# Graph-attention kernel: probabilities split with queries on partitions, turned by DMA, multiplied in 64x64 corners

## The chip, the cores and the metric

The kernel runs on one core of one Trainium2 chip. The metric is the device time of one execution in microseconds (us). Three runs of the kernel before gave 1467.03, 1469.03 and 1470.42 us, so the median is 1469.03 us.

## What is computed

128 graphs of 64 nodes and 384 features pass through two residual blocks. Stage 0 is a masked 12-head attention inside each graph; two further rounds of a one-head graph layer follow (stages E and F). Of stage 0 only this matters here:

```python
scores = jnp.einsum('bhqd,bhkd->bhqk', q, k) / jnp.sqrt(HD)
scores = scores + beta * adj_e
scores = jnp.where(adj_e > 0, scores, -9000000000000000.0)
probs = jax.nn.softmax(scores, axis=-1)
out = jnp.einsum('bhqk,bhkd->bhqd', probs, v)
```

Products are made to nearly float32 accuracy from float16 halves: each operand is split into `hi` (its float16 rounding) and `lo` (the rest), and a product is three matmuls, lo by hi, hi by lo and hi by hi.

## The kernel before

A unit is four graphs, as two tiles (`t`) of 128 nodes with two graphs (`g`) each; 32 units pass. One iteration of the loop works on three units at once: stage 0 of unit i (`u0`), stage E of unit i-1 (`uE`) and stage F of unit i-2 (`uF`). Each engine runs its own list of instructions in order, written out by hand in a function `body(i)` per engine, and engines meet only through semaphores. `FILLS` lists the order in which TensorE fills the eight PSUM banks; `wait_bank` makes TensorE wait until the last reader of a bank's former content is done.

The names used below, in the order of one iteration on TensorE: `QK` and `V` are the projections; `TE`, `TF` transposes of normalised activations; `UE`, `UF` similarities; `S` the attention scores (`scores`); `DF` (k = 0 to 5) the three dense products of stage F for tile 0 and tile 1 (`weigh`), with `AF`, the transpose of the attention matrix, between them; `P` the transposes of the exponentials `s` (`flip_probabilities`, L456); `TA` the transposes of the next unit's input `x_ln`; `DE` the dense products of stage E, with the products `CF` (`context`, L425) and the transpose `AE` between its tiles; `O` the product of probabilities and values (`attend`, L467); `CE` the last product of stage E.

For the scores, VectorE adds the mask and takes the row maximum (`score_sums`, L939 and L945), GpSimd subtracts it (`subtract_max`, L742), ScalarE takes the exponential in place (`exp_scores`, L588), TensorE turns it (L456), ScalarE copies the turned values to `px` hi (L661) and VectorE forms `px` lo (L1035). `px` holds, for each head, a 128x128 block whose two off-diagonal 64x64 corners stay zero from the start, since queries of one graph never see keys of the other. So copies of 64 partitions fill it, and `attend` multiplies whole 128x128 blocks.

For stages E and F every dense product is drained by VectorE (`weigh_full`, L917: `d_full`, and `c_E` or `c_F` for k = 1 and 4), copied by ScalarE (`weigh_hi`, L565) and completed by GpSimd (`weigh_lo`, L735); GpSimd's `mask` (L751) makes the two masked copies of the attention matrix from what ScalarE (`flip_hi`, L583) and VectorE (`flip_lo`, L922) left. `CF` and `CE` wait for all of these.

## Time and profile before

| | before |
|---|---|
| median of three runs | 1469.03 us |
| the profiled execution's own time | 1462.13 us |
| its span, first to last instruction | 1460.4 us |
| TensorE busy | 92% of the span |
| VectorE busy | 90% |
| GpSimd busy | 59% |
| ScalarE busy | 52% |
| mean granted TensorE clock | 0.984 |

An engine's busy share is the time in which it executes something; the profile models the ends of matmuls, so that a busy TensorE need not be at its peak rate, and the distance between starts tells more than the duration of one matmul. One iteration lasts 43.43 us in the middle of the run: the first `QK` matmul starts at 650.93 us, and that of the next iteration at 694.36 us. In the rows, PE is TensorE, PEld its weight loads, DVE VectorE, ACT ScalarE, POOL GpSimd and SPq the queue of SyncE; L12 is line 12 of the kernel.

### The profile page before, as it was taken

How to read it: one execution, taken by the hardware profiler on the slowest of the kernel's cores; microseconds unless marked ns; L12 is line 12 of the kernel's file. 1: busy time of each engine (PE TensorE's matmuls, PEld its weight loads, DVE VectorE, ACT ScalarE, POOL GpSimd, SP SyncE). 2: the span in 40 equal slices, each digit the busy share in tenths (PEclk: the TensorE clock that was granted, in tenths of full speed). 3: DMA queues.
4: the chain of work that ended last, by engine and by line, in shares of the span. 5: the costliest groups of instructions: out<-in, count | busy, mean ns of one | idle time of the engine just before them, and what ended most of it. 6: DMA issues, size and time to landing. Idle time of an engine off the chain costs nothing.

```text
span 1460.4 us, 38529 instructions
## 1 busy us (share of the span) xinstructions
PE 1339.5 (92%) x13376; PEld 945.9 (65%) x13376; DVE 1315.3 (90%) x3198; ACT 762.4 (52%) x1692; POOL 867.6 (59%) x1013
## 2 busy tenths in 40 slices
PE   4699999999999999999999999999999999999984
PEld 3576666666666666666676666666666667666652
DVE  5779999999999999999999999999999999999965
ACT  4555546545545545545554654654554554554431
POOL 3546666556665555666555666555666655666553
PEclk9799999999999999999999999999999999999987
DMA  7221122221112221112222112222111222111200
GB/s 237 62 63 45 49 64 72 72 61 54 40 61 72 72 61 55 38 61 72 72 65 64 46 43 69 72 72 61 44 50 61 72 72 61 54 40 52 59 35 33
DMA packets 174992, 91.43 MB, mean 63 GB/s; under 512 B 138480, under 2 KB 166512, under 8 KB 174832
## 3 DMA queue, kind: packets, MB, share of 16 engines
q1 hardware_dynamic: 174960, 91.00, 21.4%
q8 instruction: 20, 0.33, 0.1%
q14 instruction: 12, 0.10, 0.0%
HBM read 40.64 MB, written 12.58 MB: 36 GB/s over the span
## 4 chain that ended last, share of the span: by engine, by line
DVE 30%; issue 21%; POOL 18%; PE 14%; ACT 14%; DVEq 1%; DMA 1%; SPq 1%; POOLq 1%; ACTq 0%
POOL d_half L735 6%; ACT px_hi L661 5%; POOL a_masked L751 5%; DVE s L939 4%; DVE stats L838 4%; PE bank L383 3%; PE bank L425 3%; POOL hT_F L761 3%; DVE d_full L917 3%; PE bank L445 3%; PE bank L396 3%; DVE s_max L945 2%; DVE den_F L880 2%; DVE c_F L917 2%; ACT k_hi L596 2%
## 5 line engine op out<-in xcount | busy, mean ns | idle before, releaser
L383 PE MATMUL bank<-w_hi,hT_E 128*128 128x384 f16 x1152 | 297.4, 327 | 18.7 <-DVE px_lo L1035 16.7
L383 PE MATMUL bank<-w_hi,hT_F 128*128 128x384 f16 x1152 | 292.5, 327 | 0.0
L735 POOL TENSOR_TENSOR d_half<-d_full,d_half 128x384 f16<-128x384 f32 x256 | 234.2, 926 | 87.7 <-ACT d_half L565 87.0
L565 ACT CAST d_half<-d_full 128x384 f16<-128x384 f32 x256 | 127.8, 512 | 233.4 <-DVE d_full L917 229.2
L373 PE MATMUL bank<-hT_A,w_hi 128*128 128x256 f16 x1152 | 194.9, 276 | 0.0
L383 PE MATMUL bank<-w_lo,hT_F 128*128 128x384 f16 x576 | 188.4, 327 | 0.0
L383 PE MATMUL bank<-w_lo,hT_E 128*128 128x384 f16 x576 | 188.2, 327 | 0.0
L383 PEld LDWEIGHTS bank<-w_hi,hT_E 128*128 128x128 f16 x1152 | 112.8, 98 | 106.3 <-DVE px_lo L1035 28.3
L742 POOL TENSOR_TENSOR s<-s,s_max 128x768 f32<-128x768 f32 x64 | 94.2, 1472 | 123.7 <-DVE s_max L945 123.7
L373 PE MATMUL bank<-hT_A,w_lo 128*128 128x256 f16 x576 | 159.3, 277 | 6.3 <-POOL hT_A L789 6.3
L425 PE MATMUL bank<-d_half,a_masked 128*128 128x384 f16 x768 | 140.7, 326 | 21.5 <-POOL d_half L735 18.2
L383 PEld LDWEIGHTS bank<-w_hi,hT_F 128*128 128x128 f16 x1152 | 113.1, 98 | 71.0 <-issue 1.0
L588 ACT ACTIVATE s<-s 128x768 f32<-128x768 f32 x64 | 53.9, 843 | 198.2 <-POOL s L742 198.2
L1035 DVE TENSOR_TENSOR px_lo<-bank,px_hi 64x384 f16<-64x384 f32 x256 | 141.9, 554 | 7.8 <-ACT px_hi L661 0.7
L917 DVE TENSOR_TENSOR d_full<-bank,bias_rows 128x384 f32<-128x384 f32 x256 | 139.9, 547 | 7.3 <-PE bank L383 4.2
L761 POOL TENSOR_TENSOR hT_F<-hT_full,hT_F 128x256 f16<-128x256 f32 x96 | 66.2, 690 | 129.8 <-ACT hT_F L626 129.7
L373 PEld LDWEIGHTS bank<-hT_A,w_hi 128*128 128x128 f16 x1152 | 114.3, 99 | 16.2
L661 ACT CAST px_hi<-bank 64x384 f16<-64x384 f32 x256 | 120.8, 472 | 5.5
L425 PEld LDWEIGHTS bank<-d_half,a_masked 128*128 128x128 f16 x768 | 70.0, 97 | 75.7 <-POOL d_half L735 27.4
L596 ACT ACTIVATE q_both<-bank,param_cols 128x256 f16<-128x256 f32 x96 | 41.4, 465 | 135.0 <-PE bank L373 135.0
L383 PE MATMUL bank<-w_hi,hT_A 128*128 128x384 f16 x384 | 98.8, 326 | 0.0
L789 POOL TENSOR_TENSOR hT_A<-hT_full,hT_A 128x512 f16<-128x512 f32 x64 | 57.4, 918 | 56.8 <-ACT hT_A L671 56.8
(147 smaller groups left out, 3440.8 us busy)
## 6 DMA issues: line engine op xcount, KB each, us to landing
x_ln<-x SPq DMA_DIRECT2D x32, 384.0 KB, 3.1
x_res<-x SPq DMA_DIRECT2D x32, 384.0 KB, 3.1
qx_both<-q_both SPq DMA_DIRECT2D x128, 96.0 KB, 2.3
x_mid<-x_res SPq DMA_DIRECT2D x32, 384.0 KB, 2.7
x_old<-x_mid SPq DMA_DIRECT2D x32, 384.0 KB, 2.9
out<-c_F SPq DMA_DIRECT2D x32, 384.0 KB, 2.5
adj<-adj SPq DMA_DIRECT2D x64, 64.0 KB, 2.4
adj_E<-adj SPq DMA_DIRECT2D x32, 64.0 KB, 2.8
```

Source lines behind the costliest of these rows:

```text
L373: last = nc.tensor.matmul(out_ap, wh[:, w, c, m * P:(m + 1) * P], h_[:, c, hh, node0:node0 + nodes], start=(n == 0), stop=(n == 3 * C - 1))
L383: last = nc.tensor.matmul(out_ap, h_[:, c, hh, t * P:(t + 1) * P], wh[:, w, c, :], start=(n == 0), stop=(n == 3 * C - 1))
L425: last = nc.tensor.matmul(ps(g, t)[:, 0:D], a_masked[:, side, ah, t, :], d_half[:, t, side, dh, :], start=(n == 0), stop=(n == 5))
L565: nc.scalar.copy(d_half[:, t, side, 0, :], d_full[:, side, :])\
L596: nc.scalar.activation(dst[:, m % C, :], ps("QK", b)[:, part * UN:(part + 1) * UN], ACT.Identity, bias=param_cols[:, m // C, m % C:m % C + ...
L661: nc.scalar.copy(px[0][own, t, 2 * BP * b:2 * BP * (b + 1), g, :], ps("P", n)[own, 0:BP * P].rearrange("p (h q) -> p h q", q=N))\
L735: nc.gpsimd.tensor_tensor(d_half[:, t, side, 1, :], d_full[:, side, :], d_half[:, t, side, 0, :], ALU.subtract)\
L742: nc.gpsimd.tensor_tensor(rows_of, rows_of, s_max[:, t, :].unsqueeze(2).to_broadcast([P, PAIRS * G, N]), ALU.subtract).then_inc(sem["s_sub ...
L751: nc.gpsimd.tensor_tensor(a_masked[:, side, :, :, :].rearrange("p x t i -> p (x t) i"), src, m[:, :].unsqueeze(1).to_broadcast([P, 2 * T, ...
L761: nc.gpsimd.tensor_tensor(hT["F"][:, c, 1, :], hT_full[:, c, :], hT["F"][:, c, 0, :], ALU.subtract).then_inc(sem["tF_lo"], 1)
L917: nc.vector.tensor_tensor(dst, ps(g, 3 * t + which)[:, 0:D], bias_rows[:, 3 * r + which, :], ALU.add)\
L1035: nc.vector.tensor_tensor(px[1][at], ps("P", n)[own, 0:BP * P].rearrange("p (h q) -> p h q", q=N), px[0][at], ALU.subtract).then_inc(sem[" ...
```

## The change

ScalarE now takes the exponential twice from the same scores: once straight into float16 (`p_nat` hi) and once in place. GpSimd forms `p_nat` lo from the two. SyncE then starts one DMA transpose for each tile, which turns both halves at once from `p_nat` into `pT` (12 blocks of 128x128 float16 each, 384 KB). TensorE no longer turns the probabilities, and neither ScalarE nor VectorE drains them. `attend` multiplies only the two diagonal 64x64 corners, one matmul of 64 rows by 64 columns for each, in place of one of 128x128, and goes over both tiles at once, so that neighbouring matmuls write different banks. The four bank places of `P` stay empty. The weights that landed in `px` at the start land in `p_nat` and `pT`, and two clears of `px` are gone. The core of the diff:

```diff
-    + [("P", k) for k in range(4)] + [("TA", 0), ("TA", 1)]
+    + 4 * [None] + [("TA", 0), ("TA", 1)]
...
-        px = [sb(f"px_{n}", [P, T, H, G, N], F16) for n in ("hi", "lo")]
+        p_nat = sb("p_nat", [P, T, 2, PAIRS, P], F16)
+        pT = sb("pT", [P, T, 2, PAIRS, P], F16)
...
+                if live(i):
+                    if live(i - 1):
+                        sp.wait_ge(filled["O"], nth("O", i - 1, 1))
+                    for t in range(T):
+                        sp.wait_ge(sem["p_hi"], due("p_hi", i, t + 1))
+                        sp.wait_ge(sem["p_lo"], due("p_lo", i, t + 1))
+                        sp.nop(nofuse=True)
+                        sp.dma_start_transpose(pT[:, t, :, :, :].rearrange("p x a k -> p (x a) k"),
+                                               p_nat[:, t, :, :, :].rearrange("p x a k -> p (x a k)"))\
+                          .then_inc(sem["p_turned"], 16)
...
             def attend(i, u):
                 pe.wait_ge(sem["v_lo"], due("v_lo", u))
-                for t in range(T):
-                    wait_bank(pe, i, "O", t)
-                    pe.wait_ge(sem["p_lo"], due("p_lo", u, 4 * (t + 1)))
+                wait_bank(pe, i, "O", 0)
+                wait_bank(pe, i, "O", 1)
+                pe.wait_ge(sem["p_turned"], due("p_turned", u))
+                pe.nop(nofuse=True)
+                for first in range(2):
                     for h in range(H):
                         for n, (ph, vh) in enumerate(((1, 0), (0, 1), (0, 0))):
-                            last = nc.tensor.matmul(ps("O", t)[:, h * VC:(h + 1) * VC],
-                                                    px[ph][:, t, h, :, :].rearrange("p g q -> p (g q)"),
-                                                    v_half[vh][:, t, h, :], start=(n == 0), stop=(n == 2))
-                    last.then_inc(filled["O"], 1)
+                            for g in range(G):
+                                t = (first + g) % 2
+                                own = slice(g * N, (g + 1) * N)
+                                last = nc.tensor.matmul(ps("O", t)[own, h * VC:(h + 1) * VC],
+                                                        pT[own, t, ph, h // 2, (h % 2) * N:(h % 2 + 1) * N],
+                                                        v_half[vh][own, t, h, :], start=(n == 0), stop=(n == 2))
+                                if (first, h, n) == (1, H - 1, 2):
+                                    last.then_inc(filled["O"], 1)
...
             def exp_scores(u, t):
                 act.wait_ge(sem["s_sub"], due("s_sub", u, t + 1))
+                if live(u - 1):
+                    act.wait_ge(sem["p_turned"], due("p_turned", u - 1, 16 * (t + 1)))
+                nc.scalar.activation(p_nat[:, t, 0, :, :], s[:, t, :, :], ACT.Exp).then_inc(sem["p_hi"], 1)
                 nc.scalar.activation(s[:, t, :, :], s[:, t, :, :], ACT.Exp).then_inc(sem["exp0"], 1)
...
+            def probabilities_lo(u, t):
+                pool.wait_ge(sem["p_hi"], due("p_hi", u, t + 1))
+                pool.wait_ge(sem["exp0"], due("exp0", u, t + 1))
...
+                nc.gpsimd.tensor_tensor(p_nat[:, t, 1, :, :], s[:, t, :, :], p_nat[:, t, 0, :, :], ALU.subtract)\
+                    .then_inc(sem["p_lo"], 1)
...
+                if live(u0):
+                    probabilities_lo(u0, 0)
                 if live(uF):
                     weigh_lo("F", uF, 0)
+                if live(u0):
+                    probabilities_lo(u0, 1)
+                if live(uF):
                     mask("F", uF)
                     weigh_lo("F", uF, 1)
...
-                if live(u0):
-                    for n in range(2 * T):
-                        t, b = n // 2, n % 2
-                        dve.wait_ge(sem["p_hi"], due("p_hi", u0, 2 * n + 2))
-                        for g in range(G):
-                            own = slice(g * N, (g + 1) * N)
-                            at = (own, t, slice(2 * BP * b, 2 * BP * (b + 1)), g)
-                            nc.vector.tensor_tensor(px[1][at], ps("P", n)[own, 0:BP * P].rearrange("p (h q) -> p h q", q=N),
-                                                    px[0][at], ALU.subtract).then_inc(sem["p_lo"], 1)
```

The order of ScalarE in the loop, from the two exponentials to `flip_hi` of stage F and the first copy of `weigh_hi`, before:

```order
L588 ACTIVATE s<-s 128x768 [waits s_sub] x2
L583 CAST a_half<-bank 128x256 [waits filled_AF]
L564 ISA
L565 CAST d_half<-d_full 128x384 [waits d_fullF]
```

and now:

```order
L602 ISA [waits s_sub]
L603 ACTIVATE p_nat<-s 128x768 [waits p_turned]
L604 ACTIVATE s<-s 128x768
L602 REGISTER_ALU [waits s_sub]
L603 ACTIVATE p_nat<-s 128x768 [waits p_turned]
L604 ACTIVATE s<-s 128x768
L596 CAST a_half<-bank 128x256 [waits filled_AF]
```

Two more exponentials stand ahead of `a_half`, and the eight copies to `px` that stood further down are gone.

The order of GpSimd in the loop, from the norm of the next unit to the second tile of stage F, before:

```order
L722 TENSOR_TENSOR shift<-neg_mean,rstd 128x2 [waits rstd0,neg_mean0]
L734 ISA
L735 TENSOR_TENSOR d_half<-d_full,d_half 128x384 [waits d_hiF]
L734 REGISTER_ALU
L735 TENSOR_TENSOR d_half<-d_full,d_half 128x384 [waits d_hiF]
L751 TENSOR_TENSOR a_masked<-a_half,later 128x512 [waits a_hiF,a_loF]
```

and now:

```order
L726 TENSOR_TENSOR shift<-neg_mean,rstd 128x2 [waits rstd0,neg_mean0]
L753 ISA [waits exp0,p_hi]
L754 TENSOR_TENSOR p_nat<-s,p_nat 128x768 [waits p_turned]
L738 ISA
L739 TENSOR_TENSOR d_half<-d_full,d_half 128x384 [waits d_hiF]
L738 REGISTER_ALU
L739 TENSOR_TENSOR d_half<-d_full,d_half 128x384 [waits d_hiF]
L753 REGISTER_ALU [waits exp0,p_hi]
L754 TENSOR_TENSOR p_nat<-s,p_nat 128x768 [waits p_turned]
L763 TENSOR_TENSOR a_masked<-a_half,later 128x512 [waits a_hiF,a_loF]
```

The two subtractions for `p_nat` lo stand ahead of and between the steps on which `CF` waits.

The order of TensorE where the probabilities were turned, before:

```order
L242 REGISTER_ALU [waits exp0]
L456 MATMUL bank<-ident,s 128x128 [waits d_fullF]
L456 MATMUL bank<-ident,s 128x128 x2
L456 MATMUL bank<-ident,s 128x128 [waits hsF]
L456 MATMUL bank<-ident,s 128x128 x2
L513 ISA
L242 REGISTER_ALU [waits z0]
L365 MATMUL bank<-ident,x_ln 128x128 [waits d_fullF]
L365 MATMUL bank<-ident,x_ln 128x128 x3
L365 MATMUL bank<-ident,x_ln 128x128 [waits d_fullF]
L365 MATMUL bank<-ident,x_ln 128x128
L383 MATMUL bank<-w_hi,hT_E 128x384 [waits hsF]
```

and now:

```order
L400 MATMUL bank<-w_hi,hT_F 128x384
L526 ISA
L249 REGISTER_ALU [waits z0]
L382 MATMUL bank<-ident,x_ln 128x128 [waits d_fullF]
L382 MATMUL bank<-ident,x_ln 128x128 x3
L382 MATMUL bank<-ident,x_ln 128x128 [waits d_fullF]
L382 MATMUL bank<-ident,x_ln 128x128
L400 MATMUL bank<-w_hi,hT_E 128x384 [waits hsF]
```

`TA` follows `DF` directly. The first matmul of `DE` waits, now as before, for `hsF`, the second `c_F` that VectorE writes at L917.

## Rows read from the trace of the kernel before

**Rows 1.** Who waited for whom, VectorE: total us, times, longest us.

```profile
DVE c_E L931 <- PE bank L425: 26.5, 34, 1.7
```

**Rows 2.** Who waited for whom, TensorE.

```profile
PE bank L383 <- DVE px_lo L1035: 16.7, 30, 0.6
```

**Rows 3.** VectorE in one iteration: start us, us, what, and idle before it.

```profile
671.50 1.01 DVE L838 BATCH_NORM_STATS2 stats<-x_ln 128x6 f32<-128x384 f32 x2
...
674.54 0.41 DVE L922 TENSOR_TENSOR a_half<-bank,a_half 128x256 f16<-128x256 f32 x1
...
677.36 0.54 DVE L917 TENSOR_TENSOR c_F<-bank,bias_rows 128x384 f32<-128x384 f32 x1
...
680.42 4.65 DVE L1035 TENSOR_TENSOR px_lo<-bank,px_hi 64x384 f16<-64x384 f32 x8
...
694.56 0.61 DVE L931 SCALAR_TENSOR_TENSOR c_E<-c_E,diag_E,bank 128x384 f32<-128x384 f32 x1 [0.79 <-PE bank L425]
```

**Rows 4.** ScalarE in the same iteration.

```profile
673.16 0.84 ACT L588 ACTIVATE s<-s 128x768 f32<-128x768 f32 x1 [3.31 <-POOL s L742]
674.03 0.37 ACT L583 CAST a_half<-bank 128x256 f16<-128x256 f32 x1
...
675.13 1.31 ACT L548 ACTIVATE x_ln<-x_ln,shift,rstd 128x384 f32<-128x384 f32 x2
```

**Rows 5.** GpSimd in the same iteration.

```profile
674.06 0.20 POOL L722 TENSOR_TENSOR shift<-neg_mean,rstd 128x2 f32<-128x2 f32 x1
674.89 1.79 POOL L735 TENSOR_TENSOR d_half<-d_full,d_half 128x384 f16<-128x384 f32 x2 [0.64 <-ACT d_half L565]
676.65 1.35 POOL L751 TENSOR_TENSOR a_masked<-a_half,later 128x512 f16<-128x512 f16 x1
...
679.07 1.89 POOL L735 TENSOR_TENSOR d_half<-d_full,d_half 128x384 f16<-128x384 f32 x2
680.92 1.80 POOL L782 TENSOR_TENSOR x_res<-x_res,param_rows 128x768 f32<-128x768 f32 x1
...
688.09 1.16 POOL L751 TENSOR_TENSOR a_masked<-a_half,later 128x512 f16<-128x512 f16 x1
```

**Rows 6.** TensorE: first rows of QK, P, DE, CF, DE's second tile, O, CE's second tile.

```profile
650.93 0.27 PE L373 MATMUL bank<-hT_A,w_lo 128*128 128x256 f16 x1
...
675.31 1.47 PE L456 MATMUL bank<-ident,s 128*128 128x128 f32 x12
...
677.96 0.34 PE L383 MATMUL bank<-w_hi,hT_E 128*128 128x384 f16 x1
...
683.09 2.11 PE L425 MATMUL bank<-d_half,a_masked 128*128 128x384 f16 x12
...
685.41 0.33 PE L383 MATMUL bank<-w_hi,hT_E 128*128 128x384 f16 x1
...
689.79 0.18 PE L467 MATMUL bank<-v_hi,px_lo 128*128 128x33 f16 x1
...
693.38 1.15 PE L425 MATMUL bank<-d_half,a_masked 128*128 128x384 f16 x6 [0.63 <-POOL d_half L735]
```

**Rows 7.** Stretch of the 72 matmuls of O in the iteration before: us, busy (count), clock.

```profile
646.37:648.18 1.81, 1.81 (x73) 1.81 (x72) 1.81 (x4) 0.51 (x1) 0.70 (x2) 1.00 0.00 0
```

**Rows 8.** Weight loads by shape, float16 and float32: busy us, mean ns.

```profile
L467 PEld LDWEIGHTS bank<-v_hi,px_lo 128*128 128x128 f16 x768 | 59.5, 96 | 5.2 <-issue 1.8 <-DVE px_lo L1035 1.4
...
L456 PEld LDWEIGHTS bank<-ident,s 128*128 128x128 f32 x384 | 45.9, 146 | 15.0 <-ACT s L588 12.4
```

**Rows 9.** The four DMAs to qx of one iteration as SyncE's queue issued them.

```profile
656.98 2.76 SPq L313 DMA_DIRECT2D qx_both<-q_both  x4
```

**Rows 10.** The page's DMA issues: KB each, median us from issue to landing.

```profile
qx_both<-q_both SPq DMA_DIRECT2D x128, 96.0 KB, 2.3
```

**Rows 11.** ScalarE's exponentials and VectorE's first step after O, first iteration.

```profile
40.33 1.56 ACT L588 ACTIVATE s<-s 128x768 f32<-128x768 f32 x2
...
49.93 0.23 DVE L1055 RECIPROCAL o_rsum<-bank 128x12 f32<-128x12 f32 x1 [1.29 <-POOL hT_A L789]
```

More of the change, by code:

```diff
@@ L75 @@
 PER = {}
-for _g, _k in FILLS:
-    PER[_g] = PER.get(_g, 0) + 1
-LAG = {"QK": 0, "V": 0, "S": 0, "P": 0, "O": 0, "TA": -1,
+for _fill in FILLS:
+    if _fill:
+        PER[_fill[0]] = PER.get(_fill[0], 0) + 1
+LAG = {"QK": 0, "V": 0, "S": 0, "O": 0, "TA": -1,
        "TE": 1, "UE": 1, "DE": 1, "AE": 1, "CE": 1,
@@ L87, in banks @@
     for fill in FILLS:
-        if fill[0] == "AF":
+        if fill is None:
+            n += 1
+        elif fill[0] == "AF":
             out[fill] = (n + 4) % 8
@@ L448, in scores @@
                         last.then_inc(filled["S"], 1)
-            def flip_probabilities(i, u):
-                for t in range(T):
-                    pe.wait_ge(sem["exp0"], due("exp0", u, t + 1))
-                    for b in range(2):
-                        wait_bank(pe, i, "P", 2 * t + b)
-                        for pp in range(BP):
-                            last = nc.tensor.transpose(ps("P", 2 * t + b)[:, pp * P:(pp + 1) * P],
-                                                       s[:, t, BP * b + pp, :], ident[:, :])
-                        last.then_inc(filled["P"], 1)
             def attend(i, u):
                 pe.wait_ge(sem["v_lo"], due("v_lo", u))
-                for t in range(T):
-                    wait_bank(pe, i, "O", t)
-                    pe.wait_ge(sem["p_lo"], due("p_lo", u, 4 * (t + 1)))
+                wait_bank(pe, i, "O", 0)
[3 more added lines that the diff above has]
+                for first in range(2):
                     for h in range(H):
                         for n, (ph, vh) in enumerate(((1, 0), (0, 1), (0, 0))):
-                            last = nc.tensor.matmul(ps("O", t)[:, h * VC:(h + 1) * VC],
-                                                    px[ph][:, t, h, :, :].rearrange("p g q -> p (g q)"),
-                                                    v_half[vh][:, t, h, :], start=(n == 0), stop=(n == 2))
-                    last.then_inc(filled["O"], 1)
+                            for g in range(G):
[6 more added lines that the diff above has]
+                                    last.then_inc(filled["O"], 1)
             def body(i):
@@ L707, in zero_fill @@
                 for half in range(2):
-                    nc.gpsimd.memset(qx[half].rearrange("p a b c -> p (a b c)").bitcast(F32), 0.0)
-                for half in range(2):
-                    last = nc.gpsimd.memset(px[half][:, :, :, :, :].rearrange("p t h g q -> p (t h g q)").bitcast(F32),
-                                            0.0)
+                    last = nc.gpsimd.memset(qx[half].rearrange("p a b c -> p (a b c)").bitcast(F32), 0.0)
                 last.then_inc(zeroed, 1)
@@ L935, in score_sums @@
             def score_sums(u, t):
+                if live(u - 1):
+                    dve.wait_ge(sem["p_lo"], due("p_lo", u - 1, t + 1))
                 for b in range(2):
@@ L1027, in body @@
                     diagonal("E", uE)
-                if live(u0):
-                    for n in range(2 * T):
-                        t, b = n // 2, n % 2
-                        dve.wait_ge(sem["p_hi"], due("p_hi", u0, 2 * n + 2))
-                        for g in range(G):
-                            own = slice(g * N, (g + 1) * N)
-                            at = (own, t, slice(2 * BP * b, 2 * BP * (b + 1)), g)
-                            nc.vector.tensor_tensor(px[1][at], ps("P", n)[own, 0:BP * P].rearrange("p (h q) -> p h q", q=N),
-                                                    px[0][at], ALU.subtract).then_inc(sem["p_lo"], 1)
                 if live(uE):
```

25 lines of the change are left out of this document (11 added, 14 removed).

## The prediction

> **What bounds the kernel now.** I read the shares of the engines first (table above): TensorE 92% busy, VectorE 90%, so either could set the time. The views of who waited for whom tell them apart. VectorE has one wait that recurs in every iteration, 0.8 us for the last matmuls of `CE` [rows 1]; all else in its list stands back to back. TensorE waits in 30 iterations for VectorE's `px` lo [rows 2], and in each for GpSimd's last `d_half` ahead of `CE`'s second tile [rows 6]. So the time now is a loop: `CE` ends, VectorE works through its list to the drain of `DE`'s second tile, ScalarE and GpSimd finish that half, `CE` of the next iteration ends. It takes 43.43 us, from 650.93 to 694.36 us [rows 6]. To cost the change I follow this one iteration in the timeline of each engine.
>
> **What is removed.** VectorE loses the eight subtractions, 4.65 us at 680.42 [rows 3]. If the loop stayed as it is and everything else kept up, 30 iterations with all three stages would give 140 us. But an in-order list gains only what stands behind the gap. What stands ahead of it, from `CE`'s end to the second row maximum that ends just before 671.50 [rows 3], is untouched: it is dense, and it starts when the last `CE` matmul ends. So I must follow the chain from 671.50 on and see where TensorE meets it. TensorE also loses its 12 transposes, 1.3 us at 675.31 [rows 6]; ScalarE loses eight copies behind `DF`, for which nothing on the new chain waits.
>
> **What is added, in the order of the chain.**
>
> *ScalarE.* The exponential of the second tile starts at 673.16 and takes 0.84 us; `a_half` follows at 674.03 and ends at 674.40 [rows 4]. The second exponential of the tile costs 0.7 to 0.84 us (same shape, neighbours overlap a little); I take 0.8. The first tile's extra one lies in the 3.31 us of idle time ahead [rows 4]. So `a_half` ends at 675.20. VectorE's `a_half` lo stood at 674.54, 0.14 us after it was ready [rows 3]; now it starts at 675.25, 0.7 later. Behind it VectorE is dense to the second `c_F` at 677.36 [rows 3], which goes to 678.06. TensorE's first `DE` matmul waits for that (`hsF`), as it did at 677.96 [rows 6], and goes to 678.66. `x_ln` is normalised in two steps, 1.31 us from 675.13 [rows 4], so up to 677.2 now, and `TA` ends before 678.0: not the limit. The gap left by `P` is thus not used: TensorE idles in it.
>
> *TensorE from there.* `DE`'s tile is 4.38 us (685.41 to 689.79); `CF` and `AE` are 2.32 (683.09 to 685.41); each tile of `CE` is 0.98 (693.38 to 694.36) [rows 6]. The two waits for `px` lo and for `d_half` fall away if their causes keep up. 678.66 + 4.38 + 2.32 + 4.38 = 689.7 is when `O` starts, nearly as before (689.79), and with a for `O`'s own length the next `QK` starts at 689.7 + a + 2.0 = 691.7 + a. It was 694.36, so the change is a - 2.7 us per iteration.
>
> *The corners.* Before, 72 pairs of weight load and matmul take 1.81 us, 25.1 ns each [rows 7]. Now there are 144, each with 64 columns of weights and the same 33 columns moving. Nothing in the trace starts closer together than these 25 ns, so without overlap between corners a is 144 x 25.1 = 3.6 us at least. Whether the load gets slower no row shows. The nearest is float32, whose 128 columns take 146 ns where float16 takes 96 [rows 8]: 50 ns more, half of it for 64 columns, so at most 35 ns a corner if the float16 load lies inside the 25 ns and shrinks: 5.0 us. The widest bound is the spacing of `P`'s transposes, 12 in 1.3 us [rows 6], 109 ns for 128 columns, 55 for 64: 7.9 us. The lower bound is two corners side by side in the time of one pair: 1.8 us. I take 3.6, since the moving side is unchanged and the weights are fewer, and 0.2 for changing the shape at both ends: a = 3.8.
>
> The Trainium skill speaks against this in "TensorEngine Tiling (Array Packing)", section "Restrictions and Gotchas": tiling by columns turns fast weight load off; with the load of columns divided by 1.2 GHz from "TensorE: Matmul & The Clock Gate", section "LDWEIGHTS (loading the stationary operand)", a corner would be an estimated 53 ns and a 7.7 us. The 25.1 ns of the row are for loads of 128 columns, so they show nothing against it.
>
> *GpSimd.* Each subtraction has 768 elements: between 1.5 and 1.8 us, as two `d_half` (1.79) and the sum of `x_res` (1.80) [rows 5]; I take 1.6. Its list runs on from the end of `shift`, 674.26: lo of tile 0 to 675.9, `d_half` (1.76) to 677.6, lo of tile 1 to 679.2, masks (2.42, from 676.65 to 679.07) to 681.7, `d_half` (1.85) to 683.5 [rows 5]. `CF` wants the masks at 683.0 and the last `d_half` at 684.0: hidden, by 0.5 us at the narrowest. Then `x_res` 1.8, `hT_A` 1.8, `d_half` 1.8, masks 2.3, `d_half` 1.85: 693.1. `CE`'s second tile can't start before, so the next `QK` not before 694.1, whatever a is. That is a floor at 0.3 us under the iteration of now.
>
> *DMA.* The transposes start at about 675.9 and 679.3 and must land by 689.7. No row shows one. The nearest moves the same bytes inside SBUF: four DMAs of 96 KB, issued over 2.76 us, the last landing 2.3 us after its issue, some 4.4 us for 384 KB [rows 9, 10]. Two behind each other end at 684.7, 5 us in time; they may take 6.9 each. On SyncE's queue only the load of `x_ln` stands behind them, which has an iteration's time.
>
> The Trainium skill, "VectorE: DVE Perf Modes", section "The three transpose paths", has 1309 ns for one 128x128 block by DMA. Twelve blocks one after another would be an estimated 15.7 us, two transposes 31 us, and `O` would start 18 us late in each iteration.
>
> *Filling.* In the first iteration no `DE` hides the path. The exponentials end at 41.9 us, VectorE takes `O` at 49.93 [rows 11]: 8.1 us. Now two more exponentials 1.6, lo 1.6, DMA 4.4 and `O` 3.8 make 11.4. With the clears saved I put 3 us (0 to 6).
>
> **Sum.** 30 x (3.8 - 2.7) + 3 = 36 us on the profiled execution's 1462.1, which is 1498; that execution lies 6.9 under the median of 1469.0, so 1505 against the median.
>
> **The rivals.**
>
> *Corners side by side.* Neighbouring corners use other rows, columns and banks; if their loads and matmuls overlap, a is near 2.0, TensorE would reach 693.7 and GpSimd's floor of 694.1 holds: -0.3 x 30 + 3 = -6, **1463**. This is the side on which the kernel gets faster; it decides below a = 2.7, 18 ns a corner. For it: a weight load lasts 96 ns [rows 8] and yet pairs follow each other in 25, so much overlaps already. Against it: no spacing under 25 ns is seen. The Trainium skill, "TensorE: Matmul & The Clock Gate", section "Measured speedup vs the span model", has matmuls in different corners start some 4 ns apart; no run here shows that yet.
>
> *Slow corners.* Loads without overlap at 35 to 55 ns a corner: a of 5.2 to 8.1, 30 x 2.5 + 3 = 78 to 165 us more, **1547 to 1634**.
>
> *Late transposes.* If the X-bar path cuts the bytes finer than the 128-byte runs of `qx`, a transpose may take twice the row, 8.8 us: landing at 693.5, 3.8 late, 30 x (1.1 + 3.8) + 3 = 150, **1619**. Beyond 6.9 us each it decides.
>
> *VectorE's relief counts in full.* It would need the part ahead of 671.50 to start sooner; it starts at `CE`'s end, so I give it 3%, at about **1400**.
>
> **How the numbers follow.** My forecast (corners at 25 to 35 ns, 1495 to 1547) has 0.5, side by side 0.22, slow corners 0.13, late transposes 0.12, full relief 0.03. The time is that of the likeliest, 1505. From 1455 to 1580 the range holds the first two and the near part of slow corners, 0.78; the forecast's own range is 1495 to 1547. Faster or slower count from 0.2%, 3 us, which is about what a measurement here can tell. Faster: full relief and most of side by side, 0.22; same: 0.06; slower: 0.72.
>
> **What would show it.** In the profile after, the spacing of `O`'s matmuls gives a. Right is: about 0.7 us later `a_half`; TensorE idle ahead of `DE`, released by VectorE's `c_F`; no wait of `DE` or `CE` for `px`; VectorE idle some 3 us in the second half and down to about 80% busy; `O` starting without a wait for a DMA. Wrong is: a wait of `O` for `pT`, a wait of `CF` for `d_half`, or an iteration of under 43 us, which would mean that `CE` or the scores come sooner than I think.

## The result, and the profile after

| | before | after |
|---|---|---|
| median on one chip | 1468.8 us | 1493.7 us |
| span of the profiled execution | 1460.4 us | 1491.4 us |
| granted clock, mean | 0.984 | 0.961 |
| iteration with all three stages (27 of them) | 43.43 us | 44.3 us (43.4 to 45.1) |

The change makes the kernel slower: 1.0176 of before by the means of four runs each, 95% interval 1.0154 to 1.0198. The forecast was 1505 us. I measured iterations from one `stats<-x_ln` of VectorE to the next, for the 27 of them that lie between 155 and 1352 us.

The page after, its first part: busy time, share of the span and instructions of each engine.

```profile
PE 1332.3 (89%) x15296; PEld 933.6 (63%) x15296; DVE 1158.9 (78%) x2942; ACT 688.3 (46%) x1500; POOL 982.6 (66%) x1075
```

VectorE went from 90% to 78% busy, so it was relieved, and the kernel is slower all the same. Who waited for whom on TensorE after the change (total us, times, longest):

```profile
PE bank L382 <- ACT x_ln L561: 84.0, 32, 11.0
PE bank L413 <- POOL hT_F L773: 25.9, 32, 3.3
PE bank L382 <- DVE d_full L934: 8.7, 24, 0.5
...
PE bank L481 <- DMA pT<-p_nat: 3.5, 1, 3.5
```

The wait for `px` lo [rows 2] is gone. In its place TensorE waits in each iteration for ScalarE's `x_ln`, about 1.9 us, and the wait for `hT_F` has grown to 25.9 us from the 11.5 of this row of before:

```profile
PE bank L396 <- POOL hT_F L761: 11.5, 32, 3.3
```

`O` waits for a transpose only once, in the first iteration. VectorE's timeline of one iteration, to be laid beside [rows 3] (start us, us, idle before in brackets):

```profile
686.78 1.01 DVE L855 BATCH_NORM_STATS2 stats<-x_ln 128x6 f32<-128x384 f32 x2
...
690.54 0.42 DVE L939 TENSOR_TENSOR a_half<-bank,a_half 128x256 f16<-128x256 f32 x1 [0.64 <-ACT a_half L596]
...
691.45 0.60 DVE L897 SCALAR_TENSOR_TENSOR den_E<-esum_E,easum_E 128x2 f32<-128x2 f32 x1
...
693.58 0.54 DVE L934 TENSOR_TENSOR c_F<-bank,bias_rows 128x384 f32<-128x384 f32 x1
...
698.00 0.56 DVE L934 TENSOR_TENSOR d_full<-bank,bias_rows 128x384 f32<-128x384 f32 x1 [1.68 <-POOL d_half L739]
```

`a_half` lo starts 3.76 us behind the statistics; before it was 3.04 [rows 3]. VectorE now idles for it, and later for GpSimd's `d_half`. ScalarE in the same iteration, beside [rows 4]:

```profile
688.53 0.84 ACT L603 ACTIVATE p_nat<-s 128x768 f16<-128x768 f32 x1 [2.57 <-POOL s L746]
689.28 0.83 ACT L604 ACTIVATE s<-s 128x768 f32<-128x768 f32 x1
690.13 0.37 ACT L596 CAST a_half<-bank 128x256 f16<-128x256 f32 x1
690.40 0.93 ACT L578 CAST d_half<-d_full 128x384 f16<-128x384 f32 x2
691.23 1.30 ACT L561 ACTIVATE x_ln<-x_ln,shift,rstd 128x384 f32<-128x384 f32 x2
```

The added exponential is the row at 688.53: all behind it is late, `x_ln` too. TensorE there, and the window of its `O` in the iteration before (start:end, us, busy and count of PE, PEld, DVE, ACT, POOL, granted clock):

```profile
692.66 0.86 PE L382 MATMUL bank<-ident,x_ln 128*128 128x128 f32 x4 [1.91 <-ACT x_ln L561]
693.71 0.69 PE L382 MATMUL bank<-ident,x_ln 128*128 128x128 f32 x2 [0.19 <-DVE d_full L934]
694.20 0.53 PE L400 MATMUL bank<-w_hi,hT_E 128*128 128x384 f16 x1
```

```profile
661.41:663.81 2.40, 2.40 (x146) 2.37 (x145) 0.56 (x1) 0.51 (x1) 2.40 (x3) 1.00 0.00 0
```

144 corners take 2.40 us, 16.7 ns each, where 72 pairs took 1.81 [rows 7]. Now two windows after, a whole iteration and the next one:

```profile
643.50:687.30 43.80, 40.36 (x480) 28.51 (x478) 35.05 (x93) 21.05 (x46) 30.76 (x34) 1.00 0.31 78
687.30:732.00 44.70, 41.49 (x479) 28.95 (x477) 35.66 (x92) 21.05 (x46) 30.62 (x34) 0.96 0.30 76
```

The same work takes 0.9 us longer in the second, and the granted clock is 0.96 there. It is `DE`'s first tile, behind the gap ahead of `TA`, that pays:

```profile
694.20:699.66 5.46, 5.46 (x28) 3.02 (x28) 3.08 (x7) 2.05 (x6) 5.46 (x6) 0.80 0.71 150
```

A stretch at half clock (1.2 in place of 2.4 GHz) ended inside this window, whose tile took 4.38 us before [rows 6]. Between 155 and 1352 us, 16 such stretches lie after the change and none before it.

So the loss per iteration has two parts. Of the 27 iterations, 11 have no fall of the clock: 3 of them take 43.43 us, as before, and 8 take 43.8, with `hT_F` late (more on it below). The other 16 have a fall: 8 take 44.5 us on the mean and 8, with `hT_F` late, 44.9. So a late `hT_F` costs 0.38 us in 16 of 27 iterations, 0.23 on average, and a fall costs 1.1 us in 16 of 27, 0.65 on average. 27 iterations at 0.88 us are 23.9 us of the 31.0 us between the spans. The four intervals ahead of them are 4.9 us longer in sum, and 2.3 us lie in the iterations that run out.

### The profile page after: what moved, and what is told of

The parts are those of the page before. It is cut to its first block, busy times and chain, and to the rows that moved or that the text cites. A ratio compares the mean times of both kernels' runs of the same rounds, so it can differ in the third digit from the quotient of the medians.

```text
span 1491.4 us, 42100 instructions
## 1 busy us (share of the span) xinstructions
PE 1332.3 (89%) x15296; PEld 933.6 (63%) x15296; DVE 1158.9 (78%) x2942; ACT 688.3 (46%) x1500; POOL 982.6 (66%) x1075
## 3 DMA queue, kind: packets, MB, share of 16 engines
q1 hardware_dynamic: 275312, 116.17, 30.3%
## 4 chain that ended last, share of the span: by engine, by line
PE 35%; DVE 22%; issue 18%; POOL 12%; ACT 10%; DMA 1%; SPq 1%; DVEq 1%; POOLq 0%; ACTq 0%
PE bank L400 21%; POOL s L746 6%; PE bank L481 5%; PE bank L442 4%; DVE c_E L948 2%; DVE stats L855 2%; POOL hT_F L773 2%; PE bank L413 2%; ACT k_hi L612 2%; DVE stats_E L855 2%; PE bank L382 2%; ACT s L604 1%; POOL rstd_E L721 1%; DVE hT_full L1067 1%; DVE d_full L934 1%
## 5 line engine op out<-in xcount | busy, mean ns | idle before, releaser
L400 PE MATMUL bank<-w_hi,hT_E 128*128 128x384 f16 x1152 | 307.8, 342 | 3.6 <-DVE c_F L934 3.2
L739 POOL TENSOR_TENSOR d_half<-d_full,d_half 128x384 f16<-128x384 f32 x256 | 229.7, 916 | 27.4 <-ACT d_half L578 27.3
L400 PE MATMUL bank<-w_lo,hT_E 128*128 128x384 f16 x576 | 196.2, 341 | 0.0
L400 PEld LDWEIGHTS bank<-w_hi,hT_E 128*128 128x128 f16 x1152 | 117.3, 102 | 89.8 <-issue 14.9
L773 POOL TENSOR_TENSOR hT_F<-hT_full,hT_F 128x256 f16<-128x256 f32 x96 | 84.5, 888 | 125.9 <-ACT hT_F L642 125.8
L442 PE MATMUL bank<-d_half,a_masked 128*128 128x384 f16 x768 | 135.9, 326 | 2.5 <-POOL d_half L739 1.3
L603 ACT ACTIVATE p_nat<-s 128x768 f16<-128x768 f32 x64 | 54.0, 843 | 177.6 <-POOL s L746 177.6
L382 PE MATMUL bank<-ident,x_ln 128*128 128x128 f32 x192 | 43.3, 348 | 93.2 <-ACT x_ln L561 84.0
L754 POOL TENSOR_TENSOR p_nat<-s,p_nat 128x768 f16<-128x768 f32 x64 | 111.0, 1735 | 2.9 <-ACT s L604 2.9
L382 PEld LDWEIGHTS bank<-ident,x_ln 128*128 128x128 f32 x192 | 23.9, 164 | 113.2 <-issue 72.5
```

Of the source, the lines that this page charges most:

```text
L382: last = nc.tensor.transpose(ps(g, b)[:, col:col + P], src[:, t, c * P:(c + 1) * P], ident[:, :])
L400: last = nc.tensor.matmul(out_ap, h_[:, c, hh, t * P:(t + 1) * P], wh[:, w, c, :], start=(n == 0), stop=(n == 3 * C - 1))
L442: last = nc.tensor.matmul(ps(g, t)[:, 0:D], a_masked[:, side, ah, t, :], d_half[:, t, side, dh, :], start=(n == 0), stop=(n == 5))
L739: nc.gpsimd.tensor_tensor(d_half[:, t, side, 1, :], d_full[:, side, :], d_half[:, t, side, 0, :], ALU.subtract)\
L754: nc.gpsimd.tensor_tensor(p_nat[:, t, 1, :, :], s[:, t, :, :], p_nat[:, t, 0, :, :], ALU.subtract)\
L773: nc.gpsimd.tensor_tensor(hT["F"][:, c, 1, :], hT_full[:, c, :], hT["F"][:, c, 0, :], ALU.subtract).then_inc(sem["tF_lo"], 1)
```

## The experiments

Ratios are to the kernel before on the same chip, with 95% intervals. The kernel before took 1460.6 to 1461.2 us beside the experiments and 1468.8 beside the kernel after, which was not run again; against 1461 its 1493.7 us would be 1.022. So the ratios below can be set against 1.0176 only to some 0.5%, and where it matters I give the medians in us. Experiments 1 to 4 were run together, then 5 to 8, then 9 to 11, then 12. They stand by question here.

**Do corners overlap, and what do they cost alone?** Experiment 1: the kernel before, whose `O` multiplies the corners out of the `px` that it has, tiles alternating.

```diff
+for first in range(2):
+    for h in range(H):
+        for n, (ph, vh) in enumerate(((1, 0), (0, 1), (0, 0))):
+            for g in range(G):
+                t, own = (first + g) % 2, slice(g * N, (g + 1) * N)
+                matmul(ps("O", t)[own, ...], px[ph][own, t, h, g, :], v_half[vh][own, t, h, :])
```

> The kernel before with one part of the change alone: O is multiplied in 64x64 corners of px, both tiles interleaved as in the changed kernel; everything else (P, the copies on ScalarE and VectorE) stays. Corners overlap: the 144 matmuls take 2.4 us as in the changed kernel, 0.6 more than the 1.81 us of before. Theory 'chain': that 0.6 us stands where TensorE waits 0.8 us for GpSimd's last d_half ahead of CE's second tile, so it is hidden and the time stays within 0.3% of 1469 us. Rival 'the corners make TensorE slower and that is the loss': 0.6 us x 32 = 19 us more, 1488 us.

It took 1.0023 (1.0012 to 1.0034), `O` 2.40 us as after the change, the iterations 43.43 or 43.82 with a mean of 43.72, and the clock never fell. So the corners alone cost next to nothing. Its wait for `hT_F` is 29.2 us, and the iterations of 43.82 are those in which `hT_F` is late (explained at experiment 7). The profiled execution took 1473.07 us, where eight of the ten runs took 1462 to 1466, so the share of such iterations in the others is not known from it.

Experiment 5: the kernel after, one corner of the array at a time.

```diff
-for h in range(H):
-    for n, (ph, vh) in enumerate(...):
-        for g in range(G):
+for g in range(G):
+    for h in range(H):
+        for n, (ph, vh) in enumerate(...):
```

> The changed kernel with O's 144 matmuls in another order: all of one corner, then all of the other, so that neighbours share a corner. Theory 'corners overlap': spacing goes from 16.7 ns back to the 25 ns floor of one stream, O takes 3.6 us in place of 2.4, TensorE's end of the iteration is 1.2 us later and the time grows by 30 x 1.2 = 36 us, ratio to before about 1.042. Rival 'the order plays no part, smaller tiles are just faster': spacing 16.7 ns, ratio 1.018 as the changed kernel.

1.109 (1.1042 to 1.1138), twice what I had expected. Its windows of `O` and of `CE`, both tiles:

```profile
669.96:674.33 4.37, 4.37 (x146) 4.34 (x145) 0.56 (x1) 0.51 (x1) 2.80 (x3) 1.00 0.00 0
674.33:677.97 3.64, 3.64 (x16) 1.74 (x14) 2.10 (x5) 0.00 (x0) 1.95 (x2) 0.53 0.00 0
```

`O` is 30.3 ns a corner, TensorE busy all through at full clock, so the order of the matmuls alone is worth the step to 16.7 ns. In the trace of the kernel after, half of `O`'s matmuls start 2 to 7 ns behind the one before and nearly all others 19 to 36 ns behind: two neighbours do overlap. Neighbours there differ in the corner and in the bank that they write, and in experiment 5 they share both; no run has one without the other, so which of the two counts is not shown. Right behind it the clock falls, and both tiles of `CE` take 3.64 us where they took 1.96. 44 stretches at half clock lie between 155 and 1352 us. The iteration is 48.5 us, 4.2 more than after the change: `O` gives 2.0 of it, and 28 more falls in 27 iterations, at the 1.7 us that this window lost, give 1.8. The remaining 0.4 are not assigned.

**What does the clock cost?** Experiment 2: 12 matmuls of 128x384 into a bank of `DE` that is free there, in the gap ahead of `TA`, which nobody reads.

```diff
+pe.wait_ge(sem["s_sum"], due("s_sum", u0, 3))
+for _ in range(12):
+    matmul(ps("DE", 2)[:, 0:D], w_hi[:, WV, 0, 0:P], w_hi[:, WV, 0, :])
```

> The changed kernel with 12 extra matmuls of 128x384 (1.95 us) in the gap between DF and TA, into the bank that DE's third product overwrites later; they add work that the output does not use. Theory 'clock': the iterations of 44.4 to 45.0 us, which alternate with those of 43.8, come from the granted clock that falls to half for 3.4 us after TensorE's 1.9 us gap; with the gap filled the clock stays at 1.0, all iterations take 43.4 to 43.9 and the time falls by 30 x 0.5 = 15 us to about 1479. Rival 'the long iterations have another cause (DMA, contention of engines)': the time stays at 1494 or grows by what the filler delays TA, up to 1500.

1.0052 (1.0035 to 1.0068), with the added work in it. Every iteration is 43.43 us, and the clock never falls in them. One window, as above:

```profile
643.50:687.30 43.80, 42.77 (x495) 29.89 (x492) 35.77 (x91) 21.05 (x46) 30.02 (x34) 1.00 0.32 80
```

So 25.7 of the 31.0 us between the spans hang on a gap in which nothing was to be done. This is more than the falls: `hT_F` is never late here either (its wait is 12.4 us), so the run gives back both parts of the loss and does not tell them apart. What remains is 5.3 us between the spans at the same iteration as before; 5.0 of them lie in the first three intervals.

**Does the added exponential cost 0.7 us?** Experiment 10: the kernel before, and the second tile's exponential once more, into a buffer that nobody reads.

```diff
 act.wait_ge(sem["s_sub"], due("s_sub", u, t + 1))
+if t == 1:
+    activation(spare, s[:, t, :, :], Exp)
```

> The kernel before with one addition: ScalarE takes the exponential of tile 1's scores once more, to fp16 into a buffer that nobody reads (128x768, 0.84 us by the same operation's row after the change), ahead of the exponential that was there. Nothing else changes. My prediction's term: one exponential more on the way to a_half delays that by 0.8 us, less what slack x_ln's transposes and the P transposes leave there. TensorE reads x_ln behind the 12 P transposes, which wait for px_lo on VectorE; px_lo waits for the exponentials too. Theory A (the chain of ScalarE, VectorE and a_half sets the iteration): it grows by 0.5 to 0.8 us, 43.43 to 43.9 to 44.2, ratio 1.011 to 1.018. Rival: in the kernel before the wait lies elsewhere and the exponential hides behind VectorE's px_lo; within 0.1 us, ratio 1.000 to 1.002. If TensorE's new gap is long enough, the granted clock falls in some iterations as after the change, and the ratio goes above 1.02.

1.0159 (1.0146 to 1.0172): iterations of 44.14, all of them, so +0.71 us for 0.84 us of ScalarE. The clock stayed. TensorE in one of them:

```profile
685.45 0.65 PE L366 MATMUL bank<-ident,x_ln 128*128 128x128 f32 x4 [0.44 <-ACT x_ln L549]
686.38 0.44 PE L366 MATMUL bank<-ident,x_ln 128*128 128x128 f32 x2 [0.28 <-DVE d_full L920]
690.50 0.34 PE L384 MATMUL bank<-w_hi,hT_E 128*128 128x384 f16 x1 [0.56 <-DVE px_lo L1038]
```

Experiment 3: the kernel after, whose high half of tile 1 is no exponential on that path but a copy of it, behind `x_ln`'s normalisation.

```diff
-activation(p_nat[:, t, 0, :, :], s[:, t, :, :], Exp)
+if t == 0: activation(p_nat[:, t, 0, :, :], s[:, t, :, :], Exp)
 ...
     norm_apply("0", i + 1, x_ln, x_ln, "z0")
+    copy(p_nat[:, 1, 0, :, :], s[:, 1, :, :])
```

> The changed kernel with p_nat hi of the second tile made by a copy of s after x_ln has been normalised, in place of the second exponential ahead of a_half. Theory 'chain': a_half, x_ln and d_half come 0.75 us sooner, TensorE's wait ahead of TA falls from 1.9 to 1.2 us, each iteration is 0.7 us shorter and the clock falls less often: 1494 - 30 x 0.7 to 1.2 = 1458 to 1473. Rival 'GpSimd is the bound' (its list from s_sub to CE's d_half is dense): its second lo would start no sooner, nothing gained, 1490 to 1496.

0.9923 (0.9907 to 0.994): this version beats both kernels. Its iterations are 42.84, the clock never falls, and the gap ahead of `TA` is 1.09:

```profile
673.31 0.65 PE L382 MATMUL bank<-ident,x_ln 128*128 128x128 f32 x4 [1.09 <-ACT x_ln L561]
674.31 0.44 PE L382 MATMUL bank<-ident,x_ln 128*128 128x128 f32 x2 [0.35 <-DVE d_full L943]
```

**What is VectorE's relief worth?** Experiment 4: the kernel before without the eight `px` lo subtractions; `px` lo keeps the zeros of the start, so the output lacks the low half of the probabilities.

```diff
-for n in range(2 * T): ... px_lo <- bank - px_hi ...
-pe.wait_ge(sem["p_lo"], due("p_lo", u, 4 * (t + 1)))
+pe.wait_ge(sem["p_hi"], due("p_hi", u, 4 * (t + 1)))
```

> The kernel before without VectorE's eight subtractions that make px lo (px lo stays zero, so the output loses the low half of the probabilities); nothing is put in their place. It measures what the 4.65 us of VectorE are worth alone. Theory 'chain': only what stands behind them moves; DE's third product no longer waits 0.6 us, CE's second tile no longer 0.8, so each iteration falls from 43.4 to about 41.8 us: 1469 - 32 x 1.6 = about 1417. Rival 'VectorE's busy time is the bound': the whole 4.65 us counts, 1469 - 32 x 4.65 = 1320. Second rival 'TensorE is the bound already': under 0.5 us each, over 1453.

0.9648 (0.9632 to 0.9664), iterations of 41.74: of 4.65 us on the busiest engine but one, 1.7 are on the path.

**Why did `hT_F` get slower?** In the groups by line, GpSimd's `hT_F` takes 690 ns before and 888 after (rows of the kernel after):

```profile
L773 POOL TENSOR_TENSOR hT_F<-hT_full,hT_F 128x256 f16<-128x256 f32 x96 | 84.5, 888 | 125.9 <-ACT hT_F L642 125.8
```

A mean hides what happens. The timelines of GpSimd and VectorE, in one iteration of the kernel after:

```profile
675.82 2.44 POOL L773 TENSOR_TENSOR hT_F<-hT_full,hT_F 128x256 f16<-128x256 f32 x2 [0.24 <-ACT hT_F L642]
675.89 1.02 DVE L1002 SCALAR_TENSOR_TENSOR c_F<-c_F,x_old 128x384 f32<-128x384 f32 x2
```

in another iteration of the same execution:

```profile
897.72 0.67 POOL L773 TENSOR_TENSOR hT_F<-hT_full,hT_F 128x256 f16<-128x256 f32 x1 [0.24 <-ACT hT_F L642]
897.79 1.95 DVE L1002 SCALAR_TENSOR_TENSOR c_F<-c_F,x_old 128x384 f32<-128x384 f32 x2
```

and before the change:

```profile
660.91 0.67 POOL L761 TENSOR_TENSOR hT_F<-hT_full,hT_F 128x256 f16<-128x256 f32 x1 [0.24 <-ACT hT_F L626]
660.99 1.95 DVE L983 SCALAR_TENSOR_TENSOR c_F<-c_F,x_old 128x384 f32<-128x384 f32 x2
```

The two engines meet in all three, and one of them is held up: either GpSimd (one `hT_F` of 1.82 us in place of 0.67, the two additions 0.55 each), or VectorE (both additions 1.0 each, `hT_F` 0.67). GpSimd loses 1.15 us, about what both additions take, and TensorE waits for it; VectorE's loss costs the iteration nothing (43.43 us, and 43.45 in experiment 7, where neither is held up). In the kernel before it is VectorE in every iteration with all three stages, after the change GpSimd in 16 of 27. The transposes have no part in it, for experiment 1 has none and has late `hT_F` too.

That one is held up is what the Trainium skill says in "SBUF — State Buffer", section "SBUF: two separate sides": a VectorE operation with two SBUF inputs and a GpSimd one share a pair of ports, and whoever comes second is blocked for the whole instruction. The trace agrees that one stands while the other works. By the recorded starts `hT_F` comes first in both cases, so these starts don't bear out who gets the ports; but they part the cases. In the kernels in which they meet so, the first addition starts 24 to 73 ns behind `hT_F` where GpSimd is held up, and 72 to 86 ns behind where VectorE is. Why the distance differs by these few ns is open.

Experiment 7: the kernel after, with those two additions behind `madd`.

```diff
-if live(uO): c_F <- max(c_F, 0) + x1_old          # ahead of madd and v_lo
 ...
 madd <- adj0 * beta_col + madd
+if live(uO): c_F <- max(c_F, 0) + x1_old
```

> The changed kernel with one step of VectorE moved: the two additions of x_old to c_F stand behind madd, no longer beside GpSimd's three hT_F subtractions. Theory 'VectorE and GpSimd slow each other': hT_F takes 690 ns again in place of 888, TensorE's wait for it falls from 1.1 us to 0.3, the undisturbed iteration from 43.8 to 43.4, ratio about 1.008. Rival 'hT_F is late because ScalarE is late': no change, 1.018.

1.0234 (1.0217 to 1.0251), 1495.4 us against the 1493.7 of the kernel after: a miss. The cause was right: `hT_F` takes 681 ns (row below), its wait is 10.6 us instead of 25.9, and the iterations without a fall of the clock are 43.45. But the clock now falls 20 times in place of 16, and these iterations are 44.5 to 45.0. The falls cost 0.94 us per iteration on average in place of 0.65, which is more than the 0.23 that the late `hT_F` had cost.

```profile
L773 POOL TENSOR_TENSOR hT_F<-hT_full,hT_F 128x256 f16<-128x256 f32 x96 | 65.3, 681 | 129.8 <-ACT hT_F L642 129.7
```

Experiment 6: the kernel after, with `p_nat`'s low halves on VectorE.

```diff
-pool: probabilities_lo(u0, 0); probabilities_lo(u0, 1)
+dve:  probabilities_lo(u0, 0); probabilities_lo(u0, 1)   # behind E's diagonal
```

> The changed kernel with p_nat lo made by VectorE, where px lo stood before, in place of GpSimd. GpSimd loses 3.5 us per iteration. Theory 'chain over ScalarE': x_ln and a_half come no sooner, VectorE's 1.7 us lie in the idle time that it has behind the diagonals; iterations stay at 43.8 and 44.5 to 45, ratio 1.012 to 1.020. Rival 'GpSimd is the bound': 1 us or more less per iteration, ratio under 1.0.

1.0239 (1.0222 to 1.0256), 1496.1 us. VectorE takes 1.89 us for each where GpSimd took 1.74. Both ways the `x_ln` gap is the same (84.6 us in sum), and the clock falls 23 times. So where the low halves are made does not decide.

**Can the order be mended further?** Experiment 8 moved several things at once, experiment 3's step among them: `x_ln`'s statistics and normalisation forward, low halves to VectorE, LayerNorm steps of F and the subtraction of the maximum on GpSimd.

```diff
 act:  norm_apply("0", i + 1, ...) ahead of exp_scores; second_hi behind them
 pool: inverse_root("0", i + 1) ahead of subtract_max; probabilities_lo gone
 dve:  norm_stats("0", i + 1) ahead of the scores; weigh_full("DF", 1) ahead of softmax E
```

> The changed kernel with the chain shortened by moving steps, none left out: x_ln's statistics, root and normalisation stand ahead of the scores; p_nat hi of the second tile is a copy behind d_half; VectorE makes p_nat lo in its idle time; attn_E is formed behind DF's second tile; the first two steps of the output of stage F are done at the end of the iteration before. Theory 'chain': TensorE starts DE about 2 us sooner than before, O is 2.4 us, an iteration takes 40.5 to 41.5 us, 1469 - 30 x 2 to 3 = 1380 to 1410, ratio 0.94 to 0.96. Rival 'TensorE's clock and contention eat it': ratio over 0.98.

1.033 (1.0313 to 1.0348), so theory 'chain' failed. The wait of `TA` for `x_ln` is gone, and three others came, one of them inside `TA`:

```profile
PE bank L382 <- DVE d_full L931: 35.8, 29, 1.3
PE bank L382 <- ACT c_E L561: 33.3, 30, 5.0
PE bank L382 <- ACT z L561: 31.5, 30, 6.1
```

About 0.9 us each for `z` and `c_E`, which TensorE never waited for before in the steady part, and 1.2 for `d_full`, ahead of the last two transposes of `TA`. With so many moves in one I can't say which made which; only that the time went there (iterations of 44.84 to 45.6).

Experiments 9, 11 and 12 went on from experiment 3 in single steps.

```diff
 # 9
-flip_hi("AF"); weigh_hi("F", uF, 0); norm_apply("0", i + 1, ...)
+flip_hi("AF"); norm_apply("0", i + 1, ...); weigh_hi("F", uF, 0)
 # 11 = 9 and, on VectorE
-similarity_softmax_2("E", uE); weigh_full("DF", "F", 1, uF, 1)
+weigh_full("DF", "F", 1, uF, 1); similarity_softmax_2("E", uE)
 # 12 = 3, the step of 11, and
+ScalarE: weigh_hi("F", uF, 0) ahead of flip_hi("AF")
+GpSimd:  weigh_lo("F", uF, 0) ahead of probabilities_lo(u0, 0)
```

> The third experiment's kernel (the second probability half of tile 1 as a copy behind x_ln's normalisation; it took 0.9923 of before, iterations of 42.84 us, x_ln waited for by 1.09 us, then 0.35 us for d_full), and ScalarE now also normalises x_ln ahead of the two d_half conversions, 0.93 us earlier. Theory A: ScalarE's order alone held TensorE there, so the iteration falls by about 0.9 us to 41.9 and the ratio is 0.972. Theory B: in the third experiment's timeline VectorE frees the bank that the last two x_ln transposes write only with a d_full addition that starts at 673.71 and ends at 674.26, and this doesn't move; the wait changes its name from x_ln to d_full and the iteration stays within 0.1 us of 42.84, ratio 0.990 to 0.994. I hold B likelier, 0.7.

1.0177 (1.0163 to 1.0192), 1486.9 us. TensorE in experiment 9, then the step of VectorE two places ahead of `c_F`:

```profile
687.20 0.65 PE L382 MATMUL bank<-ident,x_ln 128*128 128x128 f32 x4 [0.27 <-ACT x_ln L561]
689.27 0.44 PE L382 MATMUL bank<-ident,x_ln 128*128 128x128 f32 x2 [1.41 <-DVE d_full L944]
```

```profile
687.60 1.15 DVE L912 TENSOR_TENSOR attn_E<-ea_E,rden_E 128x256 f32<-128x256 f32 x1
```

Theory B was right in kind: the wait changed its name, 0.27 + 1.41 in place of 1.09 + 0.35. It was wrong in size: the sum is 0.24 longer, since `attn_E` takes 1.15 us in place of 0.90 in experiment 3; it starts 0.05 us behind a `d_half` of GpSimd. `hT_F` was late again (887 ns on the mean), iterations without a fall are 43.1 to 43.5, and the clock fell 16 times.

> The kernel of the run before in this list, and VectorE also adds DF's second tile (d_full, c_F, d_full) ahead of E's softmax (six instructions, 2.2 us), so that the bank is free about 1.5 to 2 us earlier. Theory B: both of TensorE's waits ahead of DE now end earlier, 1.09 + 0.35 us in the third experiment, and the iteration falls by 0.7 to 1.2 us to 41.6 to 42.1, ratio 0.963 to 0.975, and the granted clock stays 1.00. Rival: E's softmax comes 2 us later and the AE transposes wait for it, or VectorE stalls for DF's second tile and everything behind it is late by as much; then 42.8 or more, ratio 0.992 or above.

1.007 (1.0057 to 1.0084), the rival. The clock fell too, 16 times: iterations are 43.08 us without a fall and 44.31 with one. The additions stood earlier in the list and did not start earlier (VectorE):

```profile
645.23 0.56 DVE L944 TENSOR_TENSOR d_full<-bank,bias_rows 128x384 f32<-128x384 f32 x1 [2.08 <-POOL d_half L749]
```

`d_full` has two buffers, and GpSimd had not yet read them, since `p_nat`'s low half of tile 0 stands ahead of it there.

> The third experiment's kernel (0.9923 of before, iterations of 42.84 us, TensorE's gaps ahead of DE 1.09 us for x_ln and 0.35 us for d_full) with three orders changed so that d_full's two buffers come free earlier: GpSimd makes d_half's low half of F's first tile ahead of p_nat's low half of tile 0 (1.64 us), ScalarE makes d_half's high half ahead of a_half, and VectorE adds DF's second tile ahead of E's softmax. x_ln's normalisation keeps its time. Theory A (in the eleventh run VectorE stood 2.08 us for d_half on GpSimd behind p_nat's low half, and this is what kept the bank): the d_full wait of 0.35 us goes, x_ln's 1.09 us stays, iterations 42.5 us, ratio 0.982 to 0.986. Rival: GpSimd is idle about 0.3 us for d_half's high half and is late by that with the masks and F's second d_half, on which VectorE waited 1.67 us in the third experiment; its chain sets the iteration, 42.84 or more, ratio 0.991 to 1.00. If TensorE's gap grows instead, the granted clock falls again and the ratio is above 1.00.

0.9972 (0.9961 to 0.9982), iterations of 43.10. TensorE's wait for `d_full` is gone, as theory A had it, but the gains stop there. First TensorE ahead of `TA` and of `CF`'s second tile, then ScalarE, then GpSimd:

```profile
676.64 0.54 PE L382 MATMUL bank<-ident,x_ln 128*128 128x128 f32 x3 [1.42 <-ACT x_ln L561]
683.60 0.65 PE L442 MATMUL bank<-d_half,a_masked 128*128 128x384 f16 x3 [0.73 <-issue]
```

```profile
674.40 0.51 ACT L578 CAST d_half<-d_full 128x384 f16<-128x384 f32 x1 [0.24 <-DVE d_full L943]
...
675.20 1.31 ACT L561 ACTIVATE x_ln<-x_ln,shift,rstd 128x384 f32<-128x384 f32 x2
```

```profile
681.62 1.88 POOL L748 TENSOR_TENSOR d_half<-d_full,d_half 128x384 f16<-128x384 f32 x2
```

ScalarE now stands 0.24 us for `d_full` ahead of `x_ln`, so `x_ln` is waited for by 1.42 in place of 1.09: an in-order list passes a wait on to all behind it. And GpSimd's `d_half` ends at 683.50, 0.1 us ahead of the matmuls at 683.60; the page calls the releaser "issue", but it is the rival's late GpSimd. Experiment 3 stays the best.

## Why the prediction was right, and where not

**The chain ahead of `DE`: right, 0.25 short.** I had `a_half` lo 3.75 us behind the statistics of `x_ln`, it was 3.76. `DE` was to start at 7.16 and started at 7.42. I had taken VectorE's stretch from there to the second `c_F` to be as long as before, and it is 0.22 longer: `den_E` takes 0.60 us (row above) in place of 0.39.

```profile
675.44 0.39 DVE L880 SCALAR_TENSOR_TENSOR den_E<-esum_E,easum_E 128x2 f32<-128x2 f32 x1
```

I named `c_F` as what holds `DE`; it ends at 694.12 and `DE` starts at 694.20, and in twelve of the fourteen kernels here (all but experiments 8 and 12) `DE` starts 0.06 to 0.07 us behind its end in each of the 27 iterations. But the profile finds TensorE's gap ahead of `TA`, released by `x_ln`, which I had called not the limit, and `TA` ends no earlier than `c_F`. Before the change `x_ln` had stood behind `P`. Experiment 10 gives the term by itself, 0.71 us per iteration where I had put 0.7.

**a, the length of `O`: wrong.** I took 3.8 us from the 25.1 ns spacing and "nothing in the trace starts closer together"; it is 2.40. The rival of corners side by side was right here: 25 ns is no floor, since the trace after has starts 2 to 7 ns apart, and experiment 5 shows that it hangs on the order. The step that failed is the use of the shortest spacing seen, which all came from one kind of neighbour, as the likeliest value. The 35 ns at my upper end don't follow from the rows either (25.1 and half of 50 are 50 ns).

The estimate of 53 ns a corner, from "TensorEngine Tiling (Array Packing)", section "Restrictions and Gotchas", and "TensorE: Matmul & The Clock Gate", section "LDWEIGHTS (loading the stationary operand)", of the Trainium skill, is not what the runs show: 30.3 ns one after another, 16.7 alternating.

**The iteration: a - 2.7, nearly right.** With a = 2.4 it gives -0.3, so 43.1. `QK` starts 22.8 us behind the statistics, as before (22.86), so the chain itself gives 0. That is 43.43 without disturbance, as in experiment 2 and in 3 of the 27 iterations after; experiment 7 has 43.45.

**What I did not foresee** is all of the 0.88 us that remain: 0.65 for the falls of the clock, a term that my sum doesn't have, and 0.23 for `hT_F`. The late `hT_F` is no new neighbour, for the same operations meet before the change; what changed is which engine is held up. With the 0.26 us by which the chain was short they come to 1.1 us, and my a was 1.4 too long. So the sum of 36 us met 31 with one term wrong and two missing. That the time was near is luck, and so is its direction: with a as measured my sum gives -0.3 x 30 + 3 = -6 us, a faster kernel. Against the medians, 1468.8 and 1493.7, the 36 us stand beside 24.9.

**GpSimd: hidden, with less room.** The low halves took 1.64 and 1.83 us where I had 1.6, and VectorE waits 1.68 us for the `d_half` behind them; TensorE doesn't. The floor of -0.3 held: no iteration of the kernel after is under 43.4.

**The transposes: right.** The two were issued over 4.98 us and landed 3.7 us after their issue (4.4 at most), where I had 4.4 each, and `O` did not wait in the steady part.

```profile
691.23 4.98 SPq L363 DMA_TRANSPOSE pT<-p_nat  x2
```

The 1309 ns a block of the Trainium skill ("VectorE: DVE Perf Modes", section "The three transpose paths") would have made an estimated 15.7 us for one transpose; the trace doesn't bear this out for twelve blocks in one DMA.

**Filling: 3 us said, 4.6 measured** in the first three intervals after the change, and 5.3 us with the end in experiment 2.

**VectorE's relief.** In my sum it stands as the two waits of TensorE that fall away, 0.6 us each [rows 2, 6]. Experiment 4 has it alone: 1.7 of the 4.65 us come off each iteration of the kernel before, 3.5%. The rival of full relief is not borne out by this, and its 1400 was not worked out: 30 times 4.65 us under 1469 is 1329. After the change even the 1.7 us don't show. `QK` starts 22.8 us behind the statistics after, 22.28 in experiment 3, 21.17 in experiment 4. So the exponential that took its place on the path accounts for 0.5 of the 1.6 us, and the longer `O` (2.40 against 1.81) for 0.6; the rest is not assigned.

## What to carry to other kernels

When work is taken from a busy engine, write down what the helpers do between its last input and the next consumer: one exponential of 0.84 us there cost 0.71 (experiment 10), and with it moved behind the consumer the kernel took 1450 us in place of 1494 (experiment 3). Of the 1.5 us per iteration between those two, 0.6 are the shorter path and the rest the falls and the late `hT_F`, which went with it. An idle gap of TensorE costs more than its length if the granted clock falls behind it; fill it or shorten it before judging a change by its waits. And change one order at a time: in experiments 8, 9 and 12 the wait that went away came back at another place.
